# Taking 640 KB of biases, norm weight and gate weights out of the early loads of an eight-core attention and feed-forward kernel

## The chip, the cores and the metric

The kernel runs on all 8 cores of one Trainium2 chip. The batch of 32 sequences is cut into 8 parts of 4, so each core works alone on its own 128 tokens with its own copy of all weights; the cores share nothing but the memory of the chip. Cores 0 to 3 are one die, 4 to 7 the other. The metric is the device time of the slowest core in microseconds, lower is better.

## The reference

The input x is 32 sequences of 32 tokens with 256 features, cond a vector of 256 for each sequence. What is computed, all in float32 and cut to its core:

```
ss, sh  = split(cond @ W_emb + b_emb)
q, k, v = (rms_norm(x, g_norm) * (1 + ss) + sh) @ W_qkv        # 16 heads of 16, q and k normed
o       = attention(q, k, v);  c = o + o @ W_out
x1      = x + causal_attention(c; w_qkv, b_qkv) @ w_out + b_out

shift1, scale1, gate1, shift2, scale2, gate2 = split(cond @ ada_w + ada_b)   # 6 x 256
h       = ln(x1) * (1 + scale1) + shift1
a       = attention(h @ qkv_w + qkv_b)                          # 16 heads of 128
xg      = x1 + gate1 * (a @ out_w + out_b)
h       = gelu((ln(xg) * (1 + scale2) + shift2) @ ffn_w1 + ffn_b1)
xc      = xg + gate2 * (h @ ffn_w2 + ffn_b2)

z       = rms_norm(xc) * norm_weight
y       = bitlinear(relu(gate)^2 * up, w_down),  gate, up = bitlinear(z, w_gate_up)
result  = x1 + y        # bitlinear: activations to 8 bits, weights to -1, 0, 1, by their mean size
```

## The kernel before

There is no outer loop: the 128 tokens fill the 128 partitions, and each core goes once through the whole chain. Every engine has its own instruction stream, written out by hand in one block per engine, and the engines are tied together by semaphores alone.

**The loads.** Everything comes in through one list of 27 transfers (`loads`, L210 to L238), which SyncE issues one after the other without a wait (L247, L248). They run in the same queue, on the core's 16 DMA engines. The order of the list is the order in which the weights are used. Each transfer has a semaphore of its own, and whoever needs its data calls `loaded(engine, name)` (L240). The list begins with x, cond and the small weights of the two first attentions. Then come the weights of the modulation: `ada_w`, the 256 x 1536 matrix in three thirds of 512 columns (in_ada0, in_ada1, in_ada2), and `rows` (L225), 1152 KB of vectors that are repeated over all partitions: `ada_b` (6 x 256), `out_b`, `ffn_b2` and `norm_w` (256 each). Behind them stand the 16-head attention's weights in four groups of four heads (`in_w_qkv_g0` to `g3`, 1536 KB each), with `in_wgu`, `in_w_out0`, `in_wdn` and `in_w_out1` between them, and at the end the two feed-forward weights, `in_w_ff1` and `in_w_ff2` (1024 KB each).

**TensorE.** The function `ada(c, first, end)` (L390) multiplies cond, repeated over the tokens, with quarters of the ada third c. Third 2 holds scale2 and gate2: its first two quarters go into the bank `ada_ps[2]`, the last two into `gate2_ps` (L396). scale2's quarters are done at L576 and L588, just before the 16-head attention; gate2's at L606, behind the last output projection and ahead of the sum of w_down (`sizes_spread(1)`), six warming products, the transposes of the second layer norm and the feed-forward block. The attention itself runs over g = 0 to 3: `project_qk(g)` waits for the group's weights (L504), then come `attend` of the group before, the values, the scores, and the output projection of the group before (L562, and L571 for the last). For g = 2 the small product `sizes_spread(0)` (L585) stands directly ahead of `project_qk(2)`. In the profile all matrix products that go through the helper `accumulate` have line 342.

**VectorE** adds `ada_b` to the products (`keep_scale`, L900, and `keep_mod`, L894; gate2's at the call behind `keep_xmT(2, k)`), and multiplies by the norm weight at L1081. For that it waits on `nw_kept`.

**GpSimd** adds shift1's bias (L320), copies `norm_w` from `rows` into a tile `nw` of its own (L321), then makes `gate1 * out_b + x1` (L324, L327). Behind `mod_kept_gate2` it makes `gate2 * ffn_b2` (L331), which VectorE adds up later.

Of the kernel before, what the change touches and what calls it, by code (L numbers as in the profile page):

```python
# [14 lines left out]
ALU = mybir.AluOpType  # L15
# [4 lines left out]
P = 128  # L20
# [25 lines left out]
ROWS = {"ada_b": 6 * D, "out_b": D, "ffn_b2": D, "norm_w": D}  # L46
PACK3 = {"qkv_b": 3 * H, "ffn_b1": KF}
ADA = 512
NA = 6 * D // ADA


def columns(pack):
# [8 lines left out]
ATR, NR = columns(ROWS)  # L61
AT3, N3 = columns(PACK3)

SHAPES = {
    "pack1": (P, N1), "pack3": (P, N3), "rows": (P, NR), "b_v2": (1, D),
    "w_emb": (KD, P, 2, KD, P), "w_k1": (P, KD, D), "w_qv1": (2, P, KD, D), "w1_fold": (P, KD, D), "w1_apply": (P, KD, D), "w_k2": (P, KD, D), "w_qv2": (P, 2, KD, D), "w_out2": (P, KD, D),
    "ada_w": (NA, P, KD, ADA), "w_gate_up": (P, KD, 2 * F), "w_down": (P, KB, D),
# [4 lines left out]
def build(nc, a, out):  # L72
    with ExitStack() as ctx:
        def sb(name, shape, dt=F32):
            return ctx.enter_context(nc.sbuf_tensor(name, shape, dt))
# [10 lines left out]
        rows, b_v2 = sb("rows", [P, NR]), sb("b_v2", [1, D])  # L86
# [8 lines left out]
        ada_b, out_b, ffn_b2, norm_w = (part(rows, ATR, n) for n in ("ada_b", "out_b", "ffn_b2", "norm_w"))  # L95
# [3 lines left out]
        w_out2, cond_rep, ada_w = sb("w_out2", [P, KD, D]), sb("cond_rep", [P, KD, N]), sb("ada_w", [P, NA, KD, ADA])  # L99
        wgu, wdn = sb("wgu", [P, KD, 2 * F]), sb("wdn", [P, KB, D])  # L100
# [45 lines left out]
        nw = sb("nw", [P, D])  # L146
# [60 lines left out]
        def heads(t, d=HD):  # L207
# [19 lines left out]
            ("in_ada2", ada_w[:, 2, :, :], a["ada_w"][2]),  # L227
# [8 lines left out]
            ("in_w_ff1", w_ff1[:, :, :], a["w_ff1"]),  # L236
            ("in_w_ff2", w_ff2[:, :, :], a["w_ff2"]),
# [16 lines left out]
        def _(pool):  # L254
# [66 lines left out]
            G.tensor_scalar(nw[:, :], norm_w, 1.0, None, ALU.mult).then_inc(sem("nw_kept"), 1)  # L321
# [7 lines left out]
            G.memset(hq[:, F:KB * P], 0.0).then_inc(sem("zeros_set"), 1)  # L329
            pool.wait_ge(sem("mod_kept_gate2"), 1)  # L330
# [6 lines left out]
        def _(pe):  # L337
# [52 lines left out]
            def ada(c, first, end):  # L390

                loaded(pe, f"in_ada{c}")
                for q in range(first, end, 2 if (end - first) % 2 == 0 else 1):
                    n = 2 * P if (end - first) % 2 == 0 else P
                    cols = slice(q * P, q * P + n)
                    dst = gate2_ps if c == 2 and q >= 2 else ada_ps[c][:, cols]  # L396
                    last = accumulate(dst, [(cond_rep[:, k, :], ada_w[:, c, k, cols]) for k in range(KD)])
                return last
# [416 lines left out]
        def _(dve):  # L815
# [254 lines left out]
            keep_mod(slice(2 * ADA + D, 3 * ADA), gate2_ps, "_gate2")  # L1070
# [7 lines left out]
            dve.wait_ge(sem("nw_kept"), 1)  # L1078
            for c in gated(y4_ps, "y4_made", gate2, xc, "xc"):
                dve.wait_ge(sem("xc_made"), c + 1)  # L1080
                mark("z_made", V.tensor_tensor(z[:, COLS[c]], xc[:, COLS[c]], nw[:, COLS[c]], ALU.mult).then_inc(sem("vector_steps"), 1))  # L1081
                dve.wait_ge(sem("vector_steps"), at["z_made"])
                mark("zmax_made", V.tensor_reduce(hmax2[:, c:c + 1], z[:, COLS[c]], AX.X, ALU.max, apply_absolute_value=True).then_inc(sem("vector_steps"), 1))
                if c == 0:
                    dve.wait_ge(sem("ss3_made"), 1)
                    V.tensor_scalar(col[S_EPS], col[S_HALF], LEAST ** 2 / D, 1e-5 * LEAST ** 2, ALU.mult, ALU.add).then_inc(sem("ss3_eps"), 1)
# [62 lines left out]
def layout(inputs):  # L1149
# [9 lines left out]
    def small_heads(w):  # L1159
# [11 lines left out]
        "rows": np.tile(np.concatenate([i["L0_cond2_ada_b"], i["L0_cond2_out_b"], i["L0_cond2_ffn_b2"],  # L1171
                                        i["L0_ffn_norm_weight"]]), (P, 1)),
# [4 lines left out]
        "w_out2": small_heads(i["L0_attn_w_out"].T), "ada_w": i["L0_cond2_ada_w"].reshape(KD, P, NA, ADA).transpose(2, 1, 0, 3),  # L1177
# [33 lines left out]
```

## Time and profile before

| | |
|---|---|
| time, median of 3 runs | 93.24 us (93.19 to 93.48) |
| the profiled execution's own time | 93.71 us |
| its span, core 4, the slowest | 92.0 us |
| spans of the 8 cores | 89.5 to 92.0 us |
| TensorE busy | 81.9 us (89% of the span) |
| VectorE, ScalarE, GpSimd busy | 56.9, 33.9, 18.4 us |
| bytes moved on core 4 | 18.79 MB in 4044 packets, mean 204 GB/s |

The span goes from a core's first to its last instruction; the time of the execution is 1.71 us longer. The profile shows for each core when an instruction ran, how long the engine stood idle ahead of it, and which event ended that idle time. The share of the granted TensorE clock is given with it (1.00 is 2.4 GHz). The transfers are finished after some 64 us; from there on the core works from what it holds.

### The profile page before, as it was taken

What the parts mean: (1) busy time and instruction counts of PE and PEld (TensorE: products, weight loads), DVE (VectorE), ACT (ScalarE), POOL (GpSimd) and SP (SyncE); (2) the same over time, 40 slices, a digit from 0 to 9 for tenths busy, and PEclk for the clock granted to TensorE, in tenths of its full rate; (3) what the DMA queues carried; (4) which work ended last, traced back from release to release, by engine and by line L of the source; (5) the groups of instructions that cost most, each with busy time, mean ns of one, the idle gap of its engine ahead of it and who ended that gap; (6) DMA issues with size and microseconds to landing.
All of it is one profiled execution on the core that took longest, in us unless ns stands there. A gap on an engine that the chain in (4) does not pass through costs nothing.

```text
span 92.0 us, 2054 instructions; the slowest of 8 cores (89.5 to 92.0 us)
## 1 busy us (share of the span) xinstructions
PE 81.9 (89%) x803; PEld 62.7 (68%) x803; DVE 56.9 (62%) x156; ACT 33.9 (37%) x84; POOL 18.4 (20%) x50
## 2 busy tenths in 40 slices
PE   5887989899979899999929999999998999969970
PEld 1266867597659694994829859986793999615350
DVE  0397068605966443565593497997868973686961
ACT  5120678323701240388302821403007585206200
POOL 6396137980600051000000000000000710000000
PEclk9999999999999999999999999999999998888888
DMA  1999799999999999999999999980000000000002
GB/s 40 231 176 213 279 350 315 327 322 299 323 328 273 373 325 306 299 358 314 315 320 343 344 326 321 331 321 32 0 0 0 7 0 0 0 0 0 4 0 57
DMA packets 4044, 18.79 MB, mean 204 GB/s; under 512 B 577, under 2 KB 962, under 8 KB 2754
## 3 DMA queue, kind: packets, MB, share of 16 engines
q1 hardware_dynamic: 3890, 18.59, 64.6%
q8 instruction: 6, 0.10, 0.4%
q10 hardware_dynamic: 144, 0.07, 0.2%
q14 instruction: 4, 0.03, 0.1%
HBM read 18.52 MB, written 0.13 MB: 203 GB/s over the span
## 4 chain that ended last, share of the span: by engine, by line
DMA 38%; PE 36%; SPq 12%; DVE 8%; issue 3%; ACT 1%; DVEq 0%
DMA w_qkv_g<-in_w_qkv 38%; PE ps L342 15%; SPq L248 12%; PE ps L635 4%; PE ps L615 4%; PE ps L562 4%; PE ps L571 2%; PE ps L551 2%; PE ps L348 1%; DVE w_qkv L1119 1%; DVE hmax L1123 1%; PE ps L541 1%; PE ps L660 1%; DVE aT L992 0%; DVE w_qkv L1133 0%
## 5 line engine op out<-in xcount | busy, mean ns | idle before, releaser
L342 PE MATMUL ps<-xmT,w_qkv_g 128*128 128x128 f32 x112 | 13.4, 277 | 1.6 <-DMA w_qkv_g<-in_w_qkv 1.6
L342 PEld LDWEIGHTS ps<-xmT,w_qkv_g 128*128 128x128 f32 x112 | 12.9, 192 | 1.8 <-DMA w_qkv_g<-in_w_qkv 1.7
L348 PE MATMUL ps<-warm 128*128 128x512 bf16 x36 | 11.2, 459 | 1.1 <-POOL eps L259 1.1
L755 ACT ACTIVATE kh<-ps,pack 128x128 f32<-128x128 f32 x16 | 4.6, 368 | 10.6 <-PE ps L342 8.6
L348 PEld LDWEIGHTS ps<-warm 128*128 128x128 bf16 x36 | 4.0, 115 | 5.7 <-issue 4.0
L331 POOL TENSOR_TENSOR xc<-mod,rows 128x256 f32<-128x256 f32 x1 | 0.7, 727 | 34.6 <-DVE mod L898 34.6
L342 PE MATMUL ps<-w_qkv_g,xmT 128*128 128x512 f32 x16 | 7.6, 599 | 0.0
L342 PE MATMUL ps<-ada_w,cond_rep 128*128 128x256 f32 (+1 forms) x28 | 6.4, 357 | 0.0
L954 DVE TENSOR_TENSOR qh<-ps,pack 128x512 f32<-128x512 f32 x4 | 2.8, 691 | 5.5 <-PE ps L342 5.5
L562 PE MATMUL ps<-w_out,aT 128*128 128x256 f32 x24 | 5.9, 388 | 0.0
L562 PEld LDWEIGHTS ps<-w_out,aT 128*128 128x128 f32 x24 | 4.4, 190 | 1.0 <-issue 0.5
L983 DVE STREAM_TRANSPOSE hpT<-hpr 32x128 f32<-32x128 f32 x16 | 4.8, 303 | 0.3
L342 PEld LDWEIGHTS ps<-ada_w,cond_rep 128*128 128x128 f32 x28 | 4.6, 192 | 0.5
L762 ACT ACTIVATE vh<-ps 128x512 f32<-128x512 f32 x4 | 2.4, 597 | 5.3 <-PE ps L342 5.3
L635 PE MATMUL ps<-w_ff,w_qkv 128*128 128x128 f32 x32 | 4.3, 300 | 0.0
L551 PE MATMUL ps<-hpT,vh 128*128 128x128 f32 x32 | 4.2, 275 | 0.0
L635 PEld LDWEIGHTS ps<-w_ff,w_qkv 128*128 128x128 f32 x32 | 4.2, 214 | 0.0
L675 ACT ACTIVATE rstd<-mv,eps 128x1 f32<-128x1 f32 x2 | 0.6, 294 | 9.4 <-DVE mv L924 9.4
L342 PEld LDWEIGHTS ps<-w_qkv_g,xmT 128*128 128x128 f32 x16 | 2.7, 190 | 2.0 <-issue 1.9
L615 PE MATMUL ps<-xmT,w_ff 128*128 128x128 f32 x32 | 3.8, 277 | 0.2 <-DVE xmT L936 0.2
L551 PEld LDWEIGHTS ps<-hpT,vh 128*128 128x128 f32 x32 | 3.9, 192 | 0.1
L615 PEld LDWEIGHTS ps<-xmT,w_ff 128*128 128x128 f32 x32 | 3.6, 192 | 0.4 <-issue 0.4
(199 smaller groups left out, 158.2 us busy)
## 6 DMA issues: line engine op xcount, KB each, us to landing
w_qkv_g<-in_w_qkv SPq DMA_DIRECT2D x4, 1536.0 KB, 29.2
w_out<-in_w_out SPq DMA_DIRECT2D x2, 1024.0 KB, 35.1
w_ff<-in_w_ff SPq DMA_DIRECT2D x2, 1024.0 KB, 40.4
ada_w<-in_ada_w SPq DMA_DIRECT2D x3, 512.0 KB, 11.6
wgu<-in_w_gate_up SPq DMA_DIRECT2D x1, 1408.0 KB, 27.9
rows<-in_rows SPq DMA_DIRECT2D x1, 1152.0 KB, 15.4
wdn<-in_w_down SPq DMA_DIRECT2D x1, 768.0 KB, 37.2
w_emb<-in_w_emb SPq DMA_DIRECT2D x2, 256.0 KB, 4.2
```

What stands on the lines that cost most here:

```text
L248: sp.dma_start(dst, src).then_inc(sem(name), 16)
L342: last = mm(dst, w, m, start=(k == 0), stop=(k == len(pairs) - 1))
L348: mm(ps[:, b, :], warm[:, :], warm[:, :].unsqueeze(1).broadcast_to([P, 4, P]), start=True, stop=True)
L551: last = mm(aT_by(g, h), vh[g % 2][:, h * DH:(h + 1) * DH], hpT[:, h, :], start=True, stop=True)
L562: last = mm(y3_ps, aT[g % 2][:, h, :], w_out[:, n, :], start=(n == 0), stop=(n == H - HG - 1))
L571: last = mm(y3_last[c], aT[g % 2][:, h, :], w_out[:, g * HG + h, COLS[c]], start=(h == 0), stop=(h == HG - 1))
L615: return mm(hf_ps[m], w_ff1[:, k, m * P:(m + 1) * P], xmT[:, k, :], start=(k == 0), stop=(k == KD - 1))
L635: last = mm(y4_ps[c], hT[:, m, :], w_ff2[:, m, COLS[c]], start=(m == 0), stop=(m == KF - 1))
L755: last = f(kh[g % 2][:, h, :], kh_ps[g % 2][:, h * N:(h + 1) * N], ACT.Identity, bias=qkv_b[:, n:n + 1])
L762: f(vh[g % 2][:, :], vh_ps, ACT.Copy).then_inc(sem("vh_kept"), 1)
L954: V.tensor_tensor(qh[g % 2][:, :, :], qh_ps[g % 2].rearrange("p (h n) -> p h n", n=N), qkv_b[:, g * HG:(g + 1) * HG].unsqueeze(2).broadcas ...
L983: last = V.transpose(hpT[seq, :, seq], hpr[seq, :, :])
```

## The change

The third ada matrix is taken apart. Its scale2 half (256 KB) stays where in_ada2 was, in a tile of its own, `ada_scale2`. Its gate2 half (256 KB) goes into a new transfer, `late`, with gate2's part of `ada_b`, with `ffn_b2` and with `norm_w` (128 KB each): 640 KB in all. `late` is issued between `in_w_ff1` and `in_w_ff2`, as transfer 27 of 28. `rows` keeps 5/6 of `ada_b` and `out_b` and has 768 KB. TensorE's last ada product, VectorE's addition of the gate2 bias and GpSimd's product with `ffn_b2` wait for `in_late`. The copy of the norm weight into `nw` is dropped, and VectorE reads it from `late`. The bytes loaded are the same in total.

```diff
@@ -43,10 +43,11 @@
 
 PACK1 = {"xT": KD * N, "cond": KD * B, "b_emb": 2 * KD, "g_norm": KD, "gq": 1, "gk": 1, "even": 1, "odd": 1,
          "b_qk2": 2 * KD, "b_out": KD}
-ROWS = {"ada_b": 6 * D, "out_b": D, "ffn_b2": D, "norm_w": D}
+ROWS = {"ada_b": 5 * D, "out_b": D}
+LATE = {"gate2_w": KD * D, "gate2_b": D, "ffn_b2": D, "norm_w": D}
 PACK3 = {"qkv_b": 3 * H, "ffn_b1": KF}
 ADA = 512
-NA = 6 * D // ADA
+NA = 2
 
 
 def columns(pack):
@@ -59,12 +60,13 @@
 
 AT1, N1 = columns(PACK1)
 ATR, NR = columns(ROWS)
+ATL, NL = columns(LATE)
 AT3, N3 = columns(PACK3)
 
 SHAPES = {
-    "pack1": (P, N1), "pack3": (P, N3), "rows": (P, NR), "b_v2": (1, D),
+    "pack1": (P, N1), "pack3": (P, N3), "rows": (P, NR), "late": (P, NL), "b_v2": (1, D),
     "w_emb": (KD, P, 2, KD, P), "w_k1": (P, KD, D), "w_qv1": (2, P, KD, D), "w1_fold": (P, KD, D), "w1_apply": (P, KD, D), "w_k2": (P, KD, D), "w_qv2": (P, 2, KD, D), "w_out2": (P, KD, D),
-    "ada_w": (NA, P, KD, ADA), "w_gate_up": (P, KD, 2 * F), "w_down": (P, KB, D),
+    "ada_w": (NA, P, KD, ADA), "ada_scale2": (P, KD, D), "w_gate_up": (P, KD, 2 * F), "w_down": (P, KB, D),
     "w_qkv": (NG, P, KD, 3, HG * DH), "w_out": (2, P, H // 2, D), "w_ff1": (P, KD, FF), "w_ff2": (P, KF, D),
 }
 
@@ -83,7 +85,7 @@
 
 
         pack1, pack3 = sb("pack1", [P, N1]), sb("pack3", [P, N3])
-        rows, b_v2 = sb("rows", [P, NR]), sb("b_v2", [1, D])
+        rows, late, b_v2 = sb("rows", [P, NR]), sb("late", [P, NL]), sb("b_v2", [1, D])
 
         def part(tile, at, name, k=None):
             t = tile[:, at[name][0]:at[name][1]]
@@ -92,11 +94,14 @@
         xT, cond = part(pack1, AT1, "xT", KD), part(pack1, AT1, "cond", KD)
         b_emb, g_norm, gq, gk = (part(pack1, AT1, n) for n in ("b_emb", "g_norm", "gq", "gk"))
         even, odd, b_qk2, b_out = (part(pack1, AT1, n) for n in ("even", "odd", "b_qk2", "b_out"))
-        ada_b, out_b, ffn_b2, norm_w = (part(rows, ATR, n) for n in ("ada_b", "out_b", "ffn_b2", "norm_w"))
+        ada_b, out_b = part(rows, ATR, "ada_b"), part(rows, ATR, "out_b")
+        ada_gate2 = part(late, ATL, "gate2_w", KD)
+        gate2_b, ffn_b2, norm_w = (part(late, ATL, n) for n in ("gate2_b", "ffn_b2", "norm_w"))
         qkv_b, ffn_b1 = (part(pack3, AT3, n) for n in ("qkv_b", "ffn_b1"))
         w_emb, w_qkv1, w_qkv2 = sb("w_emb", [P, KD, 2, KD, P]), sb("w_qkv1", [P, 3, KD, D]), sb("w_qkv2", [P, 3, KD, D])
         w1_fold, w1_apply = sb("w1_fold", [P, KD, D]), sb("w1_apply", [P, KD, D])
         w_out2, cond_rep, ada_w = sb("w_out2", [P, KD, D]), sb("cond_rep", [P, KD, N]), sb("ada_w", [P, NA, KD, ADA])
+        ada_scale2 = sb("ada_scale2", [P, KD, D])
         wgu, wdn = sb("wgu", [P, KD, 2 * F]), sb("wdn", [P, KB, D])
         w_qkv = [sb(f"w_qkv_g{g}", [P, KD, 3, HG * DH]) for g in range(NG)]
         w_out, w_ff1, w_ff2 = sb("w_out", [P, H, D]), sb("w_ff1", [P, KD, FF]), sb("w_ff2", [P, KF, D])
@@ -224,7 +228,7 @@
             ("in_ada1", ada_w[:, 1, :, :], a["ada_w"][1]),
             ("in_rows", rows[:, :], a["rows"]),
             ("in_pack3", pack3[:, :], a["pack3"]),
-            ("in_ada2", ada_w[:, 2, :, :], a["ada_w"][2]),
+            ("in_ada2", ada_scale2[:, :, :], a["ada_scale2"]),
             ("in_w_qkv_g0", w_qkv[0][:, :, :, :], a["w_qkv"][0]),
             ("in_w_qkv_g1", w_qkv[1][:, :, :, :], a["w_qkv"][1]),
             ("in_wgu", wgu[:, :, :], a["w_gate_up"]),
@@ -234,6 +238,7 @@
             ("in_w_qkv_g3", w_qkv[3][:, :, :, :], a["w_qkv"][3]),
             ("in_w_out1", w_out[:, H // 2:H, :], a["w_out"][1]),
             ("in_w_ff1", w_ff1[:, :, :], a["w_ff1"]),
+            ("in_late", late[:, :], a["late"]),
             ("in_w_ff2", w_ff2[:, :, :], a["w_ff2"]),
         ]
 
@@ -318,7 +323,6 @@
             loaded(pool, "in_rows")
             pool.wait_ge(sem("shift1_raw"), 1)
             G.tensor_tensor(shift1, shift1, ada_b[:, 0:D], ALU.add).then_inc(sem("mod_kept_shift1"), 1)
-            G.tensor_scalar(nw[:, :], norm_w, 1.0, None, ALU.mult).then_inc(sem("nw_kept"), 1)
             pool.wait_ge(sem("mod_kept1"), 1)
 
             G.tensor_tensor(xg[:, :], gate1, out_b, ALU.mult).then_inc(sem("gate1_b"), 1)
@@ -327,6 +331,7 @@
             G.tensor_tensor(xg[:, :], xg[:, :], x1[:, :], ALU.add).then_inc(sem("xg_biased"), 1)
             pool.wait_ge(sem("vh_made"), 1)
             G.memset(hq[:, F:KB * P], 0.0).then_inc(sem("zeros_set"), 1)
+            loaded(pool, "in_late")
             pool.wait_ge(sem("mod_kept_gate2"), 1)
             G.tensor_tensor(xc[:, :], gate2, ffn_b2, ALU.mult).then_inc(sem("gate2_b"), 1)
             pool.wait_ge(sem("gate2_b"), 1)
@@ -389,12 +394,16 @@
 
             def ada(c, first, end):
 
-                loaded(pe, f"in_ada{c}")
+                loaded(pe, "in_late" if c == 2 and first == 2 else f"in_ada{c}")
                 for q in range(first, end, 2 if (end - first) % 2 == 0 else 1):
                     n = 2 * P if (end - first) % 2 == 0 else P
                     cols = slice(q * P, q * P + n)
                     dst = gate2_ps if c == 2 and q >= 2 else ada_ps[c][:, cols]
-                    last = accumulate(dst, [(cond_rep[:, k, :], ada_w[:, c, k, cols]) for k in range(KD)])
+                    if c == 2:
+                        w, start = (ada_scale2, ada_gate2)[q // 2], (q % 2) * P
+                        last = accumulate(dst, [(cond_rep[:, k, :], w[:, k, start:start + n]) for k in range(KD)])
+                    else:
+                        last = accumulate(dst, [(cond_rep[:, k, :], ada_w[:, c, k, cols]) for k in range(KD)])
                 return last
 
             def fold(rr):
@@ -1067,7 +1076,9 @@
             layer_norm(2, xg[:, :].rearrange("p (c n) -> p c n", c=2), scale2, shift2)
             for k in range(KD):
                 keep_xmT(2, k)
-            keep_mod(slice(2 * ADA + D, 3 * ADA), gate2_ps, "_gate2")
+            loaded(dve, "in_late")
+            dve.wait_ge(sem("mod_made_gate2"), 1)
+            V.tensor_tensor(gate2, gate2_ps, gate2_b, ALU.add).then_inc(sem("mod_kept_gate2"), 1)
             unit(1)
             for step in range(3):
                 quantise(2, step)
@@ -1075,10 +1086,9 @@
             S_STD, S_ZMAX, S_MAX, S_INV, S_RSTD, S_STEP, S_CUBE, S_LEAST, S_HALF, S_EPS = range(10)
             col = [q8[:, j:j + 1] for j in range(10)]
             dve.wait_ge(sem("xc_biased"), 1)
-            dve.wait_ge(sem("nw_kept"), 1)
             for c in gated(y4_ps, "y4_made", gate2, xc, "xc"):
                 dve.wait_ge(sem("xc_made"), c + 1)
-                mark("z_made", V.tensor_tensor(z[:, COLS[c]], xc[:, COLS[c]], nw[:, COLS[c]], ALU.mult).then_inc(sem("vector_steps"), 1))
+                mark("z_made", V.tensor_tensor(z[:, COLS[c]], xc[:, COLS[c]], norm_w[:, COLS[c]], ALU.mult).then_inc(sem("vector_steps"), 1))
                 dve.wait_ge(sem("vector_steps"), at["z_made"])
                 mark("zmax_made", V.tensor_reduce(hmax2[:, c:c + 1], z[:, COLS[c]], AX.X, ALU.max, apply_absolute_value=True).then_inc(sem("vector_steps"), 1))
                 if c == 0:
@@ -1168,13 +1178,15 @@
     b2 = i["L0_attn_b_qkv"]
     w_down = np.concatenate([i["L0_ffn_w_down"].T, np.zeros((KB * P - F, D), np.float32)])
     shared = {
-        "rows": np.tile(np.concatenate([i["L0_cond2_ada_b"], i["L0_cond2_out_b"], i["L0_cond2_ffn_b2"],
-                                        i["L0_ffn_norm_weight"]]), (P, 1)),
+        "rows": np.tile(np.concatenate([i["L0_cond2_ada_b"][:5 * D], i["L0_cond2_out_b"]]), (P, 1)),
+        "late": np.concatenate([rows_first(i["L0_cond2_ada_w"][:, 5 * D:]).reshape(P, -1), np.tile(np.concatenate([
+            i["L0_cond2_ada_b"][5 * D:], i["L0_cond2_ffn_b2"], i["L0_ffn_norm_weight"]]), (P, 1))], 1),
         "b_v2": b2[None, 2 * D:],
         "w_emb": i["L0_cond_W_emb"].reshape(KD, P, 2, KD, P).transpose(3, 1, 2, 0, 4),
         "w_k1": w_qkv1[:, :, 1], "w_qv1": w_qkv1[:, :, 0::2].transpose(2, 0, 1, 3),
         "w1_fold": rows_first(w1.T), "w1_apply": rows_first(w1), "w_k2": w_qkv2[:, :, 1], "w_qv2": w_qkv2[:, :, 0::2].transpose(0, 2, 1, 3),
-        "w_out2": small_heads(i["L0_attn_w_out"].T), "ada_w": i["L0_cond2_ada_w"].reshape(KD, P, NA, ADA).transpose(2, 1, 0, 3),
+        "w_out2": small_heads(i["L0_attn_w_out"].T), "ada_w": i["L0_cond2_ada_w"][:, :NA * ADA].reshape(KD, P, NA, ADA).transpose(2, 1, 0, 3),
+        "ada_scale2": rows_first(i["L0_cond2_ada_w"][:, NA * ADA:5 * D]),
         "w_gate_up": rows_first(i["L0_ffn_w_gate_up"].T), "w_down": rows_first(w_down),
         "w_qkv": i["L0_cond2_qkv_w"].reshape(KD, P, 3, NG, HG * DH).transpose(3, 1, 0, 2, 4),
         "w_out": i["L0_cond2_out_w"].reshape(2, H // 2, P, D).transpose(0, 2, 1, 3), "w_ff1": rows_first(i["L0_cond2_ffn_w1"]),
```

## Rows read from the trace of the kernel before

**Rows 1.** table of cores: span in us, mean granted TensorE clock.

```profile
core 0: 91.1 us, clock 0.966
core 1: 90.9 us, clock 0.961
core 2: 89.5 us, clock 0.994
core 3: 91.5 us, clock 0.994
core 4: 92.0 us, clock 0.967
core 5: 90.5 us, clock 0.969
core 6: 91.0 us, clock 0.968
core 7: 91.0 us, clock 0.967
```

**Rows 2.** chain of waits, core 4: start, us, what.

```profile
...
12.75 34.94 DMA w_qkv_g<-in_w_qkv
```

**Rows 3.** TensorE timeline, core 4: start, us, what, idle before.

```profile
45.83 0.28 PE L585 MATMUL ps<-wsum,ones 128*128 128x2 f32 x2
47.73 3.84 PE L342 MATMUL ps<-xmT,w_qkv_g 128*128 128x128 f32 x32 [1.62 <-DMA w_qkv_g<-in_w_qkv]
...
66.10 2.02 PE L571 MATMUL ps<-w_out,aT 128*128 128x128 f32 x16 [0.16 <-DVE aT L992]
...
67.96 1.03 PE L342 MATMUL ps<-ada_w,cond_rep 128*128 128x256 f32 x4
```

**Rows 4.** the same timeline, core 2.

```profile
45.87 0.28 PE L585 MATMUL ps<-wsum,ones 128*128 128x2 f32 x2
46.01 3.82 PE L342 MATMUL ps<-xmT,w_qkv_g 128*128 128x128 f32 x32
...
64.36 2.02 PE L571 MATMUL ps<-w_out,aT 128*128 128x128 f32 x16 [0.16 <-DVE aT L992]
```

**Rows 5.** the same timeline, in this order cores 0, 1, 3, 6, 7.

```profile
46.27 0.28 PE L585 MATMUL ps<-wsum,ones 128*128 128x2 f32 x2
46.70 3.84 PE L342 MATMUL ps<-xmT,w_qkv_g 128*128 128x128 f32 x32
...
46.58 3.84 PE L342 MATMUL ps<-xmT,w_qkv_g 128*128 128x128 f32 x32 [0.20 <-DMA w_qkv_g<-in_w_qkv]
...
47.93 3.84 PE L342 MATMUL ps<-xmT,w_qkv_g 128*128 128x128 f32 x32 [1.29 <-DMA w_qkv_g<-in_w_qkv]
...
46.76 3.84 PE L342 MATMUL ps<-xmT,w_qkv_g 128*128 128x128 f32 x32 [0.39 <-DMA w_qkv_g<-in_w_qkv]
...
46.40 0.28 PE L585 MATMUL ps<-wsum,ones 128*128 128x2 f32 x2
46.78 3.84 PE L342 MATMUL ps<-xmT,w_qkv_g 128*128 128x128 f32 x32
```

**Rows 6.** stretch 46 to 60, core 4: last columns clock, DMA share, GB/s.

```profile
46.00:60.00 14.00, 12.38 (x118) 10.81 (x119) 10.23 (x26) 4.65 (x12) 0.00 (x0) 1.00 1.00 331
```

**Rows 7.** feed-forward weights, core 4: issue ns, starts; us to landing.

```profile
L248 SPq DMA_DIRECT2D w_ff<-in_w_ff x2: 4432/4776/5121, 19.9 to 24.3; - x2
...
DMA to landing us min/median/max: 39.4/40.4/41.4
```

**Rows 8.** GpSimd timeline, core 4.

```profile
24.29 0.86 POOL L321 TENSOR_SCALAR nw<-rows 128x256 f32<-128x256 f32 x1
33.20 0.74 POOL L324 TENSOR_TENSOR xg<-mod,rows 128x256 f32<-128x256 f32 x1 [8.05 <-DVE mod L898]
```

**Rows 9.** stretch 76 to 88, cores 0, then 2; columns as rows 6.

```profile
76.00:88.00 12.00, 10.65 (x62) 5.94 (x62) 9.14 (x31) 3.14 (x9) 0.00 (x0) 0.81 0.00 1
...
76.00:88.00 12.00, 8.42 (x58) 4.53 (x56) 9.06 (x31) 3.00 (x9) 0.00 (x0) 1.00 0.00 1
```

More of the change, by code:

```diff
@@ L145, in build @@
         z, squares, res, y_gated = (emb_room[:, j * D:(j + 1) * D] for j in range(4))
-        nw = sb("nw", [P, D])
         q8 = sb("q8", [P, 12])
```

## The prediction

> **What bounds the kernel now.** I read four views in this order. First the table of cores, because the time is that of the slowest: the spans lie between 89.5 and 92.0 us, core 4 is last with 92.0 and core 3 next with 91.5 [rows 1]. Then the chain of waits of core 4: its first long piece is one transfer, the third group of attention weights (w_qkv_g2), on its way for 34.94 us from 12.75 and in use from 47.73 [rows 2]. Before it stand the DMA issues, behind it an almost unbroken line of TensorE work. Third, the TensorE timeline around that load: core 4 finishes its small product of weight sums (L585, start 45.83), then stands still for 1.62 us, and starts g2 at 47.73, released by the transfer [rows 3]. Fourth, the same place on core 2, the only core where the weights are there in time: L585 at 45.87, g2 at 46.01, so 0.14 us from start to start [rows 4]. From g2 to the last output projection (L571) core 4 takes 66.10 - 47.73 = 18.37 us and core 2 takes 64.36 - 46.01 = 18.35. So nothing makes up for a late g2, and nothing goes slower when it isn't late: a stall there is handed to the end one for one.
>
> So each core can be asked how much of its span is that stall, as (start of g2 - start of L585) - 0.14. Core 4: 1.90 - 0.14 = 1.76 us. Core 0: 46.70 - 46.27 - 0.14 = 0.29. Core 7: 46.78 - 46.40 - 0.14 = 0.24. For the others the idle time named in the row is used; on core 4 it reads 1.62 where the start-to-start count gives 1.76, 0.14 more, and so core 3 has 1.29 + 0.14 = 1.43, core 6 has 0.53 and core 1 has 0.34 [rows 3 to 5]. Core 2 has none. Core 5 has no row here and is held by its span of 90.5.
>
> **The transfers.** While g2 is awaited the core's 16 DMA engines are full (share 1.00) and bring in 331 GB/s [rows 6]. The loads stand in one queue in the order written, so a load arrives when all bytes ahead of it have. What matters is how many bytes are ahead.
>
> Removed ahead of w_qkv_g0: rows shrinks from 9 to 6 columns of D, 3 x 256 x 4 x 128 bytes = 384 KB, and the third ada load from 512 to 256 KB. Together 640 KB = 0.655 MB, at 331 GB/s 1.98 us. Every load from g0 to w_ff1 should land 1.98 us sooner; rows itself about 1.2 us sooner. On core 4 that is 0.22 more than its stall, on all others at least 0.5 more. The stall at g2 therefore goes to zero everywhere: gain 1.76 us on core 4.
>
> What is late next? All weights behind g2 also move 1.98 us and TensorE moves at most 1.76, so no load from g3 to w_ff1 gets closer to its use. Loads ahead of rows are untouched. Their number and order stay as they are.
>
> Added: the new transfer (late, 640 KB) between w_ff1 and w_ff2. Before, w_ff1 was issued at 19.9 and took 41.4 us, landing at 61.3; w_ff2 was issued at 24.3, took 39.4 and landed at 63.7 [rows 7]. The bytes in total don't change: w_ff1 now lands at about 59.3, late where w_ff1 did, at 61.3, w_ff2 at 63.7 still. The first user of late is TensorE's second ada product for gate2, at 67.96 on core 4 [rows 3], after the change at 66.20. Slack 4.9 us. Queued behind this wait on TensorE are the spread of the down weights' sum, the six warming products, the transposes and the feed-forward block, all of them on the path to the end, so each us that late came after 66.2 would cost a us. VectorE's gate2 addition and GpSimd's gate2 x bias come after that product; they wait on the same semaphore and find it long set. Price: none, by 4.9 us.
>
> SyncE issues 28 loads where it issued 27. The two w_ff issues already take 4.4 and 5.1 us each [rows 7], held up by a full queue; the engine then has nothing to do until the result. An issue more in that place, from 0.4 us up to another 5.1, still puts w_ff2 into the queue before 35 us, against a landing at 63.7. Cost 0; it is passed on only if the queue should run dry.
>
> Smaller pieces. GpSimd drops the copy of the norm weight (L321, 0.86 us at 24.29); behind it the engine is idle 8.05 us until gate1 [rows 8], so the copy's end releases nobody. 0 gained. VectorE drops one wait (nw_kept, long met) and reads the weight from another tile of the same shape and type. TensorE makes the same products of the same shapes, from three tiles in place of one. Rows of 2 KB and 5 KB per partition replace rows of 4 KB and 9 KB: 128 row pieces more in 4044 packets, 3% if each cost a mean packet and nothing if only bytes count. As the row above gives bytes at a steady rate, I take 0; at 3% of the 640 KB's 1.98 us nothing changes. These small edits together: between -0.1 and +0.2 us, taken as 0.
>
> **The sum.** Core 4 becomes 92.0 - 1.76 = 90.2. It is no longer the slowest: core 3 is 91.5 - 1.43 = 90.1, core 0 is 91.1 - 0.29 = 90.8, core 7 is 91.0 - 0.24 = 90.8, core 6 is 90.5, core 1 is 90.6, core 5 at most 90.5, core 2 is 89.5. So the slowest is 90.8 and the profiled execution would have gained 92.0 - 90.8 = 1.2 us, not 1.76: its 93.71 us would have been 92.5. That execution stands 0.47 us above the median of the timed runs (93.24). The stall depends on how eight cores share the memory, so it is the part that varies; two readings of the median are possible. If in the timed runs the cores without a stall are as in the profile, the floor is 92.5 and the gain 0.7. If the 0.47 us is spread over everything, the full 1.2 is due and the time is 92.0. The first fits the mechanism better, the second I weigh a little: 92.4 us, 0.9% under the median.
>
> **Rivals.**
> (a) The whole 1.2 us come off the median: 92.0 (91.7 to 92.2). For it: timed runs spread only from 93.19 to 93.48, so a stall of 1 us on some core may be in each. Against: nothing then explains the 0.47.
> (b) The timed runs hardly have the stall. Six of eight cores lose 0.34 us or less, or 0.53 on core 6. If in a median run the worst stall is that of an ordinary core, the gain is 0.2 to 0.3 and the time 93.0, within what can't be told from no change (0.3%, 92.96 to 93.52, is what a measurement of this kernel can resolve). The same result follows if the change doesn't do what it says, for instance when the transfers ahead are held by something other than bytes; the steady rate speaks against that.
> (c) The TensorE clock falls earlier, and the kernel is slower. The granted clock of core 0 is 0.81 of 2.4 GHz from 76 to 88 us, between the two levels, and that of core 2 is 1.00 in the same stretch [rows 9]. It costs: from L571 to the end core 4 needs 25.9 us, core 2 needs 25.1. Ahead of the fall the engine had worked almost without a break since g2. Without the stalls at 46 us the cores of a die work denser and more in step. If the clock fell at 66 us instead of about 75, nine more us of work bound by TensorE would be stretched by up to 1 / 0.81 = 1.23; for some 7 of them on the path that is 1.6 us, and the time is 94.0. It decides against the change once it falls some 4 us earlier (4 x 0.23 = 0.9, the whole gain). For it: neighbouring cores fall and others don't, so it hangs on load. Against: core 2, the one core that has no stall at all, kept 1.00.
> The Trainium skill (TensorE: Matmul & The Clock Gate, Part 1, the note on the peak-current limiter) says that dense work of several cores takes a whole die to 13/16 of the clock for as long as the load lasts. By that rule cores 2 and 3 should have fallen with 0 and 1; here the trace disagrees for these (mean 0.994 for both against 0.966 and 0.961 in rows 1), though the level, 0.81, is the page's. A die that falls as a whole would change nothing for core 0, which sets the time at 0.81 already.
> (d) late is late after all. It needs a landing past 66.2 and, to make the kernel slower, past some 67.4; the stream of all loads ends at 63.7. Price 1 us per us.
>
> **Chances.** Forecast (92.2 to 92.8): 0.50. Rival a: 0.20. Rival b: 0.19. Rival c: 0.08. Rival d: 0.03. Faster by over 0.3% (below 92.96) takes the forecast, a, and two fifths of b, together 0.78; within 0.3%: the rest of b and a little of c, 0.14; slower: 0.08. The range leaves out the lower end of a and most of c and d: 91.8 to 93.1.
>
> **What would show it.** In the changed profile no wait on w_qkv_g2 on any core, and L585 to g2 at 0.14 us on all; w_qkv_g0 to w_ff1 on their way about 2 us less; the GB/s unchanged and the stream ending near 62 to 64 us; late landed near 61 and nobody waiting for it; the spans of all cores within 89.5 to 91, with core 0 or 7 the last and not 4. It would be wrong if core 4's or 3's span stayed above 91.2, if a wait on another load took the place of g2's, or if the clock fell before 70 us.

## The result and the profile after

On one chip the changed kernel takes 92.32 us (median of 20 runs, 91.96 to 93.16), the kernel before 93.47 us (20 runs, 92.49 to 96.48). The ratio is 0.992, with a 95% interval of 0.990 to 0.995. In some executions of any kernel the cores of one die run at a lower clock, or the time is over 1.5% above the kernel's shortest, and the ratios in this document leave such executions out, so they differ a little from the quotient of the medians; only the kernel with 320 KB more, further down, had no other executions. The forecast was 92.4 us with 91.8 to 93.1 as range, against the 93.24 us shown before.

The table of cores of the changed kernel, to be held against [rows 1] (span in us, mean granted TensorE clock):

```profile
core 0: 90.6 us, clock 0.967
core 1: 90.4 us, clock 0.967
core 2: 90.2 us, clock 0.966
core 3: 90.2 us, clock 0.967
core 4: 90.5 us, clock 0.967
core 5: 90.2 us, clock 0.967
core 6: 90.1 us, clock 0.963
core 7: 90.6 us, clock 0.963
```

Before, the cores lay between 89.5 and 92.0 us. Now all are between 90.1 and 90.6. Core 4 went from 92.0 to 90.5, core 3 from 91.5 to 90.2; core 2, which never waited, went up from 89.5 to 90.2, for a reason given further down.

TensorE's timeline of core 4 in the changed kernel (start, us, what, idle time ahead), which answers to [rows 3]:

```profile
46.06 0.28 PE L594 MATMUL ps<-wsum,ones 128*128 128x2 f32 x2
46.20 1.03 PE L347 MATMUL ps<-xmT,w_qkv_g 128*128 128x128 f32 x7
...
64.55 2.02 PE L580 MATMUL ps<-w_out,aT 128*128 128x128 f32 x16 [0.16 <-DVE aT L1001]
66.41 1.03 PE L347 MATMUL ps<-late,cond_rep 128*128 128x256 f32 x4
```

The small product and the g2 products start 0.14 us apart, as on core 2 before [rows 4]; the idle time of 1.62 us has gone, and no load is named as a releaser. (The second row shows the first 7 of g2's 32 products.) From g2 to the last output projection it is 18.35 us, where it was 18.37. So the core lost the wait and nothing came in its place. The product with the late data starts at 66.41.

The transfers of core 0, from the list of issues (KB, us from issue to landing) with SyncE's timeline (start, us), in the order g2's issue, g2's landing, late's issue, late's landing:

```profile
12.55 0.71 SPq L253 DMA_DIRECT2D w_qkv_g<-in_w_qkv  x1
...
w_qkv_g<-in_w_qkv SPq DMA_DIRECT2D x1, 1536.0 KB, 32.2
...
20.45 5.90 SPq L253 DMA_DIRECT2D late<-in_late  x1
...
late<-in_late SPq DMA_DIRECT2D x1, 640.0 KB, 40.5
```

g2 lands at 12.55 + 32.2 = 44.8 us on core 0, 1.5 us ahead of its use at 46.26. On core 4 it was 12.19 + 32.5 = 44.7, where it had been 12.75 + 34.94 = 47.7 [rows 2]: 3.0 us earlier. The late data lands at 61.0 on core 0, 5.5 us ahead of its first user, which starts there at 66.47. The rate is what it was; the stretch from 46 to 60 us of core 4 (last columns clock, DMA share, GB/s), against [rows 6]:

```profile
46.00:60.00 14.00, 14.00 (x161) 12.29 (x160) 11.84 (x29) 4.65 (x12) 0.00 (x0) 1.00 0.99 333
```

In it TensorE is now busy for 14.00 us of 14.00, where it was 12.38.

### The profile page after: what moved, and what is told of

It reads as the page before. It is cut to its first block, busy times and chain, and to the rows that moved or that the text cites. A ratio compares the mean times of both kernels' runs of the same rounds, so it can differ in the third digit from the quotient of the medians.

```text
span 90.6 us, 2054 instructions; the slowest of 8 cores (90.1 to 90.6 us)
## 1 busy us (share of the span) xinstructions
PE 82.6 (91%) x803; PEld 64.0 (71%) x803; DVE 57.1 (63%) x156; ACT 33.9 (37%) x84; POOL 17.6 (19%) x49
## 2 busy tenths in 40 slices
DMA packets 4188, 18.79 MB, mean 207 GB/s; under 512 B 593, under 2 KB 978, under 8 KB 3026
## 4 chain that ended last, share of the span: by engine, by line
PE 71%; DVE 14%; DMA 4%; issue 4%; ACT 3%; DVEq 0%; SPq 0%
PE ps L347 33%; PE ps L571 6%; PE ps L644 5%; DMA w_emb<-in_w_emb 4%; PE ps L624 4%; PE ps L560 3%; PE ps L580 2%; PE ps L422 2%; PE ps L525 2%; PE ps L353 2%; PE ps L550 2%; PE ps L440 2%; PE ps L497 1%; ACT vblk L697 1%; PE ps L503 1%
## 5 line engine op out<-in xcount | busy, mean ns | idle before, releaser
L336 POOL TENSOR_TENSOR xc<-mod,late 128x256 f32<-128x256 f32 x1 | 0.7, 727 | 32.9 <-DVE mod L1081 32.9
L347 PE MATMUL ps<-ada_w,cond_rep 128*128 128x256 f32 x16 | 4.3, 392 | 0.0
L800 ACT ACTIVATE w_qkv<-ps,pack 128x128 f32<-128x128 f32 x8 | 2.8, 366 | 1.4 <-PE ps L624 1.0
```

The source lines that it names most:

```text
L347: last = mm(dst, w, m, start=(k == 0), stop=(k == len(pairs) - 1))
L800: f(hT[:, m, :], hf_ps[m], ACT.Gelu, bias=ffn_b1[:, m:m + 1]).then_inc(sem("hT_kept"), 1)
```

## The experiments

The theory: the gain is the wait on w_qkv_g2, and only the bytes ahead of g2 count for it. The rivals: the gain is from the other edits (the smaller rows, the split, the dropped copy), another load takes g2's place, or the late data has less slack than it seems. The stall of a core is counted as in the prediction, (start of g2 - start of the product of weight sums) - 0.14 us. In the kernel before the seven cores with rows and core 5 (0.23) have a mean stall of 0.60 us and a worst of 1.76.

Each ratio below is to the kernel before, run beside it on the same chip; in brackets stands its 95% interval. In the diffs "..." marks lines left out.

**The changed kernel again**, the mark for the others of its chip.

> The changed kernel itself, as the mark for the others on the same chip. Ratio to the kernel before 0.99 (0.987 to 0.995). If the gain is the lost wait on w_qkv_g2, no core has that wait in its profile, the small product of the weight sums and the g2 products start 0.14 us apart on all cores, and the spans are 89.5 to 90.9 us. Rival: the gain comes from elsewhere (the dropped copy, smaller rows); then the wait may still be there.

Measured: 0.990 (0.983 to 0.996). Later it ran once more beside other kernels:

> The changed kernel once more, as the mark for the three others of this chip. Ratio to the kernel before 0.990 (0.985 to 0.995); no core waits for w_qkv_g2.

Measured: 0.993 (0.988 to 0.999). None of the 16 cores of these two profiles has a stall at g2.

**The same bytes ahead of g2 as before.**

```diff
             ("in_ada2", ada_scale2[:, :, :], a["ada_scale2"]),
+            ("in_late", late[:, :], a["late"]),
             ("in_w_qkv_g0", w_qkv[0][:, :, :, :], a["w_qkv"][0]),
...
-            ("in_late", late[:, :], a["late"]),
             ("in_w_ff2", w_ff2[:, :, :], a["w_ff2"]),
```

> The changed kernel with one line moved: the 640 KB transfer is issued directly behind the scale2 weights, ahead of w_qkv_g0, so the bytes ahead of g2 are those of the kernel before, while the split, the smaller rows and the dropped copy stay. Theory (only bytes ahead of g2 count): ratio 1.00 (0.997 to 1.003), g2 again lands at 46.4 to 47.7 us and cores wait 0.2 to 1.8 us for it. Rival (the split, the smaller rows or the dropped copy bring the gain): ratio stays at 0.99.

Measured: 0.999 (0.994 to 1.003). TensorE's timeline of cores 4 and 7 in this kernel:

```profile
45.17 0.28 PE L594 MATMUL ps<-wsum,ones 128*128 128x2 f32 x2
46.49 3.84 PE L347 MATMUL ps<-xmT,w_qkv_g 128*128 128x128 f32 x32 [1.03 <-DMA w_qkv_g<-in_w_qkv]
...
46.68 3.84 PE L347 MATMUL ps<-xmT,w_qkv_g 128*128 128x128 f32 x32 [0.99 <-DMA w_qkv_g<-in_w_qkv]
```

The wait is back, with a mean stall of 0.63 us over the eight cores against 0.60 in the kernel before, and the gain is gone. Everything else in this kernel is as in the changed one. The interval leaves the other edits 0.6% at most, and taken directly against the changed kernel beside it this one is 0.9% slower (93.37 against 92.53 us, means of seven and five executions). So the bytes ahead of g2 make the gain, and for the other edits nothing is left that can be measured. One thing the profile shows too: its slowest core, core 1 with 91.2 us, is not held up by g2 (0.27 us) but reached the first attention group late, at 32.85; such cores are taken up below.

**The dropped copy alone.**

```diff
-            G.tensor_scalar(nw[:, :], norm_w, 1.0, None, ALU.mult).then_inc(sem("nw_kept"), 1)
...
-            dve.wait_ge(sem("nw_kept"), 1)
...
-                mark("z_made", V.tensor_tensor(z[:, COLS[c]], xc[:, COLS[c]], nw[:, COLS[c]], ALU.mult).then_inc(sem("vector_steps"), 1))
+                mark("z_made", V.tensor_tensor(z[:, COLS[c]], xc[:, COLS[c]], norm_w[:, COLS[c]], ALU.mult).then_inc(sem("vector_steps"), 1))
```

> The kernel before without GpSimd's copy of the norm weight (VectorE reads it from rows), nothing else. Theory (8 us of idle time stand behind the copy): ratio 1.000 (0.997 to 1.003), waits on g2 as in the kernel before. Rival (the copy disturbs VectorE or the transfers): 0.998 or less.

Measured: 1.003 (0.999 to 1.008), mean stall at g2 0.55 us. No gain, as the 8 us of idle time behind the copy [rows 8] said.

**256 of the 640 KB.**

```diff
-ROWS = {"ada_b": 5 * D, "out_b": D}
-LATE = {"gate2_w": KD * D, "gate2_b": D, "ffn_b2": D, "norm_w": D}
+ROWS = {"ada_b": 6 * D, "out_b": D, "ffn_b2": D, "norm_w": D}
+LATE = {"gate2_w": KD * D}
...
```

> The changed kernel with only gate2's 256 KB of weights in the late transfer; gate2's bias, the feed-forward bias and the norm weight stay in rows as in the kernel before (the dropped copy stays dropped). Theory (1 us of lateness per us of bytes ahead, 256 KB = 0.79 us at 331 GB/s): cores that wait for g2 by less than 0.8 us in the kernel before lose the wait, those at 1.4 and 1.8 us keep 0.6 and 1.0. The slowest core gains 0.3 to 0.8 us: ratio 0.995 (0.991 to 0.998), between the kernel before and the changed one. Rival (any move of these weights brings the whole gain): 0.990.

Measured: 0.994 (0.990 to 0.998). Core 1 has the longest wait that is left:

```profile
47.26 3.84 PE L348 MATMUL ps<-xmT,w_qkv_g 128*128 128x128 f32 x32 [1.03 <-DMA w_qkv_g<-in_w_qkv]
```

Its stall is 1.17 us, those of the others 0 to 0.49, the mean 0.32. That lies between 0.60 and 0, as the bytes do. The ratios of this kernel and the full change overlap, so the profile shows the dose and the time alone does not.

**640 KB more, the other way.**

```diff
             ("in_ada2", ada_w[:, 2, :, :], a["ada_w"][2]),
+            ("in_filler", w_ff2[:, 0:5, :].rearrange("p k n -> p (k n)"), a["filler"]),
             ("in_w_qkv_g0", w_qkv[0][:, :, :, :], a["w_qkv"][0]),
...
+                if name == "in_w_ff2":
+                    sp.wait_ge(sem("in_filler"), 16)
```

> The kernel before with a further 640 KB loaded directly ahead of w_qkv_g0 into a place that w_ff2 overwrites later; SyncE waits for it ahead of issuing w_ff2. The extra data is used by nobody. Theory (bytes ahead at 331 GB/s): g2 lands 1.98 us later on every core, and as the engine waits for it on nearly every core already, the time rises by 1.9 to 2.0 us, ratio 1.021 (1.017 to 1.024); w_qkv_g0 becomes late by some 1 us too, which is part of the 2.0 and not on top. Rival (there is slack that takes it up): under 1.0 us, ratio below 1.01.

Measured: 1.035 (1.027 to 1.044), more than the theory's 1.021; the ratio rests on three executions. The stalls at g2 do what was said: 2.12 to 3.19 us, in the mean 2.66, that is 2.05 more than the 0.60 of the kernel before, where 1.98 was worked out. (The first group, g0, which was to be late by some 1 us too, is waited for on two cores only, 0.43 us at most.) The rest of the time is something that the theory lacked. TensorE's timeline of core 6 and then core 7 of this kernel, g2 and the last output projection of each:

```profile
49.87 5.47 PE L345 MATMUL ps<-xmT,w_qkv_g 128*128 128x128 f32 x32 [3.05 <-DMA w_qkv_g<-in_w_qkv]
...
69.87 2.02 PE L574 MATMUL ps<-w_out,aT 128*128 128x128 f32 x16 [0.16 <-DVE aT L995]
...
49.17 3.84 PE L345 MATMUL ps<-xmT,w_qkv_g 128*128 128x128 f32 x32 [2.76 <-DMA w_qkv_g<-in_w_qkv]
...
67.54 2.02 PE L574 MATMUL ps<-w_out,aT 128*128 128x128 f32 x16 [0.16 <-DVE aT L995]
```

And the stretch from 50 to 53.5 us of the same two cores, core 6 first (the third column from the end is the granted clock):

```profile
50.00:53.50 3.50, 3.50 (x18) 3.50 (x19) 0.00 (x0) 0.00 (x0) 0.00 (x0) 0.51 0.96 336
...
50.00:53.50 3.50, 3.50 (x33) 3.50 (x33) 0.40 (x1) 2.16 (x5) 0.00 (x0) 1.00 0.97 336
```

Core 6 stood idle for 3.05 us, took up g2, and then worked at 0.51 of the full clock, the lower of the two levels (1.2 GHz), for some 3.4 us before it rose to 1.00 again. Its way from g2 to the last projection is 20.00 us, that of core 7 18.37. So the fall costs 1.63 us on top of the wait, and 2.05 + 1.63 = 3.68 us would be a ratio of 1.039. It met five cores (0, 1, 3, 5 and 6, stalls of 2.95, 2.12, 2.39, 2.74 and 3.19 us) and spared three (2, 4 and 7, stalls of 2.62, 2.32 and 2.91): at these lengths a wait may bring the fall or not, and the length alone doesn't decide it. The comparison is between cores of one execution.

The timed runs give the mean clock of each core. In this profile a core with one such episode shows 0.979 to 0.982 there, and 0.946 or 0.950 (cores 0 and 1) where the clock also ran at 0.81 near the end. In the runs of the kernel before that were measured beside the experiments, 19 of 552 cores have such a mean (17 near 0.98, two near 0.95). The two experiments that keep the whole wait, the transfer ahead of w_qkv_g0 and the dropped copy, have it on 8 of 192. The changed kernel has it on none of 264, and its six variants, in whose profiles g2 is in time or 1.2 us late at most, on 2 of 488, both near 0.95. Two cores of the kernel before with 0.982 had spans of 92.3 and 92.6 us, in an execution of 94.32 us. So the change takes away now and then more than the wait itself. That this is the clock's fall behind a long wait at g2 is inferred for these runs, from the mean clock alone; one of the two cores of the variants belongs to the kernel with w_emb0 on ScalarE's queue, in whose profile g2 is never late, so it stays open whether a long wait at g2 is the only way to it.

**320 KB more.**

```diff
+            ("in_filler", w_ff2[:, 0:5, 0:D // 2], a["filler"]),
...
```

> The kernel before with 320 KB more ahead of w_qkv_g0 (half of what the earlier run added; unused data again). 320 KB are 0.99 us at 331 GB/s. In the run with 640 KB the waits on g2 were 2.1 to 3.2 us, and on five of eight cores the granted clock then fell to 0.50 for some 3.4 us, which cost 1.63 us more. Theory (a us per us as long as the clock holds): waits of 1.0 to 2.3 us, no or few cores with a clock of 0.50 behind them, ratio 1.011 to 1.015. Rival (the clock falls behind any wait that is longer than those of the kernel before): several cores with 0.50, ratio over 1.020.

Measured: 1.057 (1.047 to 1.067). This time settles nothing: it is more than the 640 KB cost, which the mechanism can't give, for the reason named under the result, and the filler came in pieces of 512 bytes (4700 packets in all, against 4044 in the kernel before). The profile, from the shortest of the seven executions (95.60 us), does say two things. The mean stall is 1.69 us, 1.09 more than the 0.60 of the kernel before, where 0.99 was worked out. And the clock fell again: TensorE's timeline of core 6 and then core 3, g2 and the last output projection of each:

```profile
47.92 5.46 PE L345 MATMUL ps<-xmT,w_qkv_g 128*128 128x128 f32 x32 [1.80 <-DMA w_qkv_g<-in_w_qkv]
...
67.92 2.02 PE L574 MATMUL ps<-w_out,aT 128*128 128x128 f32 x16 [0.16 <-DVE aT L995]
...
47.89 3.84 PE L345 MATMUL ps<-xmT,w_qkv_g 128*128 128x128 f32 x32 [1.39 <-DMA w_qkv_g<-in_w_qkv]
...
66.26 2.02 PE L574 MATMUL ps<-w_out,aT 128*128 128x128 f32 x16 [0.16 <-DVE aT L995]
```

Core 6 needs 20.00 us for the way and core 3 needs 18.37. The five cores with stalls of 1.94 to 2.74 us all need 20.00, the three with 0, 0.57 and 1.53 us don't. That is against the theory of this run, which had no or few cores fall. In the two profiles together ten of thirteen stalls of 1.94 us and more brought the fall; no stall of up to 1.76 us did, in any profile.

**The transfer directly behind g2.**

```diff
             ("in_w_qkv_g2", w_qkv[2][:, :, :, :], a["w_qkv"][2]),
+            ("in_late", late[:, :], a["late"]),
```

> The changed kernel with the 640 KB transfer issued directly behind w_qkv_g2. g2 has the same bytes ahead of it as in the changed kernel, g3 and all behind it the same as in the kernel before. Theory (g2's is the only load whose lateness counts): g2 is in time; g3 lands near 54.4 us as in the kernel before and is wanted at 54.6 now, so the ratio is as the changed kernel's, 0.992, at most 0.3 us worse. Rival (g3 takes g2's place): waits of 0.5 to 1.5 us on g3 and a ratio of 0.998 to 1.00.

Measured: 0.992 (0.988 to 0.996), not told apart from the changed kernel. g2 is in time on all cores. g3 has become the tight one, late on three cores, most on core 5 (the row shows the first 15 of g3's 32 products):

```profile
55.27 1.94 PE L347 MATMUL ps<-xmT,w_qkv_g 128*128 128x128 f32 x15 [0.54 <-DMA w_qkv_g<-in_w_qkv]
```

The idle time in the row is 0.54 us, but core 5 takes 19.15 us from g2 to the last output projection in place of 18.35, so this wait costs it 0.80; on the other two cores it costs 0.39 and 0.16. The ratio doesn't show this. So what had to be given was room ahead of g2; with the place that the change chose g3 gets it as well.

**The transfer as the very last.**

> The changed kernel with the 640 KB transfer issued behind w_ff2, as the last of all. Theory (the late data has slack): it lands at 63 to 64 us and is wanted at 66.0 to 66.4, w_ff2 lands 2 us earlier than in the changed kernel; ratio as the changed kernel's, 0.990 to 0.992, and no wait on it. Rival (the slack is smaller than the trace tells): a wait ahead of gate2's product, ratio above 0.995.

Measured: 0.994 (0.990 to 0.998), with no wait on it. On core 0 it is issued at 27.0 and lands 36.5 us later, at 63.5, and is used at 66.09. The ratio is not told apart from the changed kernel's; 2.6 us of slack are still there.

**What is left between the cores.** With g2 out of the way two things still spread the cores: when they reach the first 16-head group, and the clock at the end. Of the 80 cores in the first ten profiles (all but those of the changed kernel's third measurement, of the kernel with 320 KB more and of the last two experiments), 72 reach that group at 30.6 to 32.1 us and 8 at 32.67 us or later (the expectations below, written ahead of the full count, say 7). On two of the eight waits for early weights account for it; on the other six both blocks of early products are slow. TensorE's timeline of such a core (core 1) and of a usual one (core 0) of the kernel with the transfer last, the two blocks of products with w_emb:

```profile
5.67 2.05 PE L347 MATMUL ps<-cond_rep,w_emb 128*128 128x128 f32 x8 [0.59 <-DMA w_emb<-in_w_emb]
...
7.93 1.78 PE L347 MATMUL ps<-cond_rep,w_emb 128*128 128x128 f32 x8
...
5.75 1.15 PE L347 MATMUL ps<-cond_rep,w_emb 128*128 128x128 f32 x8 [0.17 <-DMA w_emb<-in_w_emb]
...
6.94 1.05 PE L347 MATMUL ps<-cond_rep,w_emb 128*128 128x128 f32 x8
```

The late core takes 2.05 and 1.78 us for the blocks, against 1.15 and 1.05 on core 0, and reaches the group at 32.79 in place of 31.32. The profile writes a granted clock of 1.00 for both in that stretch, so what the array's clock was there isn't shown by that column. A slow first block alone is common and does little: on core 6 of the changed kernel the two blocks took 2.04 and 1.05 us, and it reached the group at 31.43.

These late cores matter for the time. In the five longest of the changed kernel's 20 executions (92.82 to 93.16 us) the slowest core has a span of 91.1 to 91.4 us at a mean clock of 0.999 or 1.000, like core 4 of the kernel with the transfer last (91.1 us, 1.000), which is one of the late ones. In the fifteen shorter ones the slowest core has 90.2 to 90.9 us at 0.960 to 0.967, a core whose clock fell near the end. That the former are late cores is inferred from span and clock. Three attempts went at them:

```diff
-            ("in_w_emb0", w_emb[:, 0, :, :, :], a["w_emb"][0]),
...
+            act.dma_start(w_emb[:, 0, :, :, :], a["w_emb"][0]).then_inc(sem("in_w_emb0"), 16)
             nc.scalar.preload_act_table_set("natural_log_exp_and_others")
```

> The changed kernel with the first weight block (w_emb0, 256 KB) issued from ScalarE's queue at its start, beside SyncE's issue of the first pack, so that it and all others are issued 0.43 us earlier. With g2's wait gone, what differs between cores is when they reach the first 16-head group (30.6 to 32.0 us), and they wait up to 1.0 us for w_emb at 5 to 8 us. If these waits are what spreads the cores: ratio to the kernel before 0.987, 0.3 us under the changed kernel. Rival (the first pack, which all engines wait for, shares the transfer engines with w_emb0 and lands later by as much as w_emb0 gains; ScalarE's table load starts later): no gain, or 0.2 us of loss.

Measured: 0.998 (0.994 to 1.002). It is no gain over the changed kernel. The waits for w_emb have gone on most cores, but on core 0 the first pack is in use from 4.08 us, on core 0 of the changed kernel from 2.92: the rival's mechanism. Two of its cores are among the eight late ones, without any wait for w_emb. In its timed runs 23 of 104 cores have a span of 91.0 us or more at a mean clock of at least 0.99, in those of the changed kernel 13 of 264, so it may have made late cores more frequent.

```diff
             accumulate(ss_ps, [(ones[:, :], xsq[:, k, :]) for k in range(KD)]).then_inc(sem("ss_made"), 1)
+            keep_warm(2, 7)
```

> The changed kernel with two warming products more, between TensorE's first sum of squares and the products with w_emb. With g2 out of the way, 7 of 80 cores profiled so far reach the first 16-head group at 32.7 us or later, where the others are there at 30.6 to 32.1; on these the products ahead of 9 us take 2.0 us for eight instead of 1.1, the pace of the start. If that is the array still at the lower level of its clock after idling ahead of w_emb, the two products keep it busy and no core is past 32.2; ratio 0.986 to 0.989 and a smaller spread. Rival (the two products take 0.4 to 0.9 us and delay the cores whose w_emb is early): ratio 0.993 to 0.996.

Measured: 0.996 (0.989 to 1.002), and core 6 still reaches the group at 33.44 us. The theory that two products more keep every core from it has fallen.

```diff
             accumulate(ss_ps, [(ones[:, :], xsq[:, k, :]) for k in range(KD)]).then_inc(sem("ss_made"), 1)
+            keep_warm(1, 7)
...
                 if m == 0:
-                    keep_warm(1, 7)
+                    keep_warm(2, 7)
```

> The changed kernel with one warming product more ahead of the first w_emb block and one more between the two blocks. Same theory as the run before with half the price at the first place: no core past 32.2 us at the first 16-head group, ratio 0.986 to 0.989. Rival: no change of the late cores or a delay of 0.2 to 0.4 us on all, ratio 0.992 to 0.995.

Measured: 0.991 (0.986 to 0.997), beside 0.993 (0.988 to 0.999) of the changed kernel. No core of the one profile is past 32.15 us, but with eight late cores in ten profiles a clean one is no sign: half of them, the one of the changed kernel included, had none. This does not show a gain. What makes a core start slowly stays open, and no version beat the changed kernel.

## Why the prediction was right, point by point

**The stall is the bound and is handed on.** It held. All eight cores show 0.14 us between the two products, and 18.35 to 18.36 us from g2 to the last projection. Putting the bytes back ahead of g2 gave the time back (0.999). One sentence of this step was too wide: "handed to the end one for one" holds for the waits of up to 1.76 us in the profile of before. Behind stalls of 1.94 to 3.19 us ten of thirteen cores paid 1.63 us more, by the clock.

**The bytes and the rate.** 1.98 us was the estimate for 640 KB. Over the eight cores g2's stall rose by 2.05 us with 640 KB more, by 1.09 with 320 KB more, and fell from 0.60 to 0.32 us with 256 KB less. Single transfers scatter more than that: on core 4 g2 landed 3.0 us earlier, on core 0 1.9 us earlier (44.8 in place of 12.93 + 33.73 = 46.7). The rate in the stretch is 333 GB/s for 331.

**The late transfer.** Estimated landing 61.3, slack 4.9; measured 61.0 and 5.5 on core 0, and nobody waits. SyncE's issue of it took 5.90 us there and 6.90 on core 4, above the 5.1 that was to bound it; it cost nothing all the same, as the last load was in the queue by 30.2 us. Even as the last load of all it kept 2.6 us.

**Nothing else takes its place.** It held; g3 stays in time with the transfer where it is, and costs a core up to 0.80 us with it ahead of g3.

**The small edits.** Taken as 0; alone, the dropped copy measured 1.003 (0.999 to 1.008). The packets rose from 4044 to 4188, by 144 where 128 were counted, without a trace in the rate.

**The sum.** Core by core: core 0 and 7 were to be 90.8 and the last, and are 90.6 and the last. Core 6 was to be 90.5 and is 90.1, core 1 90.6 and 90.4, core 4 90.2 and 90.5, core 3 90.1 and 90.2, core 2 89.5 and 90.2. The slowest came out 0.2 us lower: cores 0 and 7 reached the first attention group 0.16 and 0.22 us earlier than in the profile before, which the sum had kept fixed. The profiled execution lost 1.4 us of span for the 1.2 worked out.

**From the profile to the median.** Two readings were given, 92.5 and 92.0, and 92.4 taken. The measured 92.32 lies between them, nearer the first, and the ratio with its interval is a gain of 0.5 to 1.0 us, which takes in the first reading's 0.7 and leaves out the second's 1.2. The argument behind 92.5, a fixed floor of the cores without a stall, is not shown: after the change the slowest core of an execution still lies between 90.2 and 91.4 us. That 92.4 came so near the median is in part luck, since it was weighed between two readings and not worked out.

**The clock, which is where the prediction failed in a part.** Rival c was held unlikely because "core 2, the one core that has no stall at all, kept 1.00". That argument did not hold, and [rows 1] spoke against it already: core 3, with the second longest stall (1.43 us), had kept its clock as well (mean 0.994). In the changed kernel's profile cores 2 and 3 have 0.81 like all others, the stretch from 76 to 88 us on core 2 against [rows 9]:

```profile
76.00:88.00 12.00, 10.28 (x60) 5.39 (x58) 9.02 (x31) 3.14 (x9) 0.00 (x0) 0.81 0.00 1
```

That explains core 2's rise: its way from the last projection to the end took 25.1 us before and takes 25.9 now. But it isn't an effect of the change that repeats. When the changed kernel was run again, cores 4 to 7 kept the full clock in that stretch with no stall ahead of it, core 4 among them:

```profile
76.00:88.00 12.00, 8.39 (x57) 4.49 (x55) 9.01 (x31) 2.96 (x9) 0.00 (x0) 1.00 0.00 1
```

Their spans were 89.1 to 89.6 us. Which cores fall changes from execution to execution in both kernels. By the mean clock of the timed runs (0.96 to 0.97 marks such a core) 279 of 552 cores fell in the kernel before and 164 of 264 in the changed one. Among its six variants, which have g2 in time or nearly so, the share goes from 31 of 104 to 79 of 96, so whether the change makes the fall a little more frequent stays open. On the cores that fall it begins at 74.0 to 75.0 us in the changed kernel and at 74.5 to 76.0 before, not some 4 us earlier as the rival needed. So rival c, a fall so early that the kernel gets slower, did not happen, though the reason given against it was wrong. The prediction's remark that the trace disagrees with the Trainium skill (TensorE: Matmul & The Clock Gate, Part 1, the note on the peak-current limiter) on whole dies holds for the profile of before; in the changed kernel's profile all eight cores, both dies, are at 0.81 from 76 to 88 us.

**The rivals.** a, the whole 1.2 us off the median (92.0): not reached, and outside the interval of the ratio. b, hardly any gain: refuted, the interval of the ratio ends at 0.995. d, the late data late: refuted by the slack of 5.5 us.

## What to carry to other kernels

Where one queue feeds an engine that is otherwise never idle, look for the load whose landing is its use, and take out from ahead of it whatever is used later; the bytes divided by the rate of that stretch say how far it moves, and the spans of all cores say how much of that the slowest one can use. Here 1.98 us of room took a stall of 1.76 us off the slowest core and was worth 0.8% of the time (0.5 to 1.0%), since the cores without a long stall stood only 1.2 us below the slowest. Put what is taken out behind all tight loads and not only behind the one that was late: directly behind g2 the time was the same within its interval, but g3 was waited for on three cores.

## What the runs showed of the hardware

- Stalls of 1.94 to 3.19 us of TensorE, waiting for data, were followed on ten of thirteen cores by some 3.4 us at the lower level of its clock (0.50), worth 1.63 us; on three cores with stalls of 2.32, 2.62 and 2.91 us the clock stayed at 1.00, as it did behind all stalls of up to 1.76 us.
- The fall to 0.81 in the last 16 us costs about 0.8 us of a core's span (25.9 against 25.1 us from the last projection on, core 2 after and before) and takes other cores from one execution to the next.
- 6 of 80 cores run both blocks of products between 5 and 11 us at about half the pace of the others (2.05 and 1.78 us on the core shown, in place of 1.15 and 1.05) and reach the first attention group 0.7 us or more behind the slowest of the 72 usual ones; the granted clock is written as 1.00 there.
